# One padded layout of x, large products for V, H and the attention, and a chain over two pairs of batches

## What was changed

x comes in once, turned, in blocks of 64 columns of which 56 hold four channels and 8 are zero padding (512 KB a pair). H is two plain float32 products of 448 columns with weights scaled by the group norm; V is 16 products per pair with blocks of x as the stationary side, copied to `vs` by ScalarE; the attention is 32 products of `vs` with a block diagonal that holds two slots per row group. That block diagonal is filled by 8 DMAs per unit (a unit is two pairs) instead of four ScalarE copies per pair. The 64 energy products per pair write tiles of 28 partitions at 64c + 32b. The mixing is two accumulated products over the whole unit, which also drops the selection of diagonals. Layer norm and softmax run once per unit on 32 x 14 columns; the shift of the softmax moves from VectorE to GpSimd, the layer variance to ScalarE. The lag of the outputs is 7 steps (3 before).

```diff
-X_SLOTS = 10
...
+UNIT = 2
...
+X_SLOTS = 16
+V_SLOTS = 8
+W_SLOTS = 4
+RES_SLOTS = 4
+B_SLOTS = 16
+BD_SLOTS = 2
+O_LAG = 7
+STATS_LEAD = 5
...
+        xt = sb("xt", [P, X_SLOTS, COLS])
+        res = sb("res", [P, RES_SLOTS, 2 * HALF])
+        wts = sb("wts", [P, W_SLOTS, P + EMB])
+        ht = sb("ht", [P, 2, 2 * GROUPS, ROWS])
+        vs = sb("vs", [P, V_SLOTS, SETS, BLOCKS, EMB])
...
+        ps_h = psum("ps_h", [P, SIDES, 512])
+        ps_v = psum("ps_v", [P, SETS, BLOCKS * EMB])
+        ps_e = psum("ps_e", [P, 512])
         ps_m = psum("ps_m", [P, 512])
+        ps_o = psum("ps_o", [P, 2, 512])
...
+        def columns(q, at=0, n=COLS):
+            return xt[:, q % X_SLOTS, at:at + n]
+        def data_columns(q, j):
+            return columns(q, j * COLS // 2, COLS // 2).rearrange("p (g w) -> p g w", w=FOUR)[:, :, 0:DATA]
...
+            def store(q):
+                k = q % RES_SLOTS
+                sp.wait_ge(res_ready, 2 * (q + 1))
+                sp.dma_start(out_t[q], res[:, k]).then_inc(stored[k], DMA)
+            def move_attention(u):
+                k = u % BD_SLOTS
+                sp.wait_ge(att_t_ready, u + 1)
+                after(sp, o_mm, UNIT * (u - BD_SLOTS + 1))
+                for c in range(2):
+                    for b in range(SETS):
+                        for j in range(2):
+                            rows, to = FOUR * c + QUAD * b, FOUR * c + ROWS * j
+                            sp.dma_start(att_bd[to:to + ROWS, k, :, b, j],
+                                         att_t[rows:rows + ROWS, u % 2, :, BLOCKS * j:BLOCKS * (j + 1)]
+                                         ).then_inc(att_moved[k], DMA)
...
+            for q in STEPS:
+                o, u = q - O_LAG, (q - STATS_LEAD) // UNIT
                 if has(o):
+                    store(o)
                     if has(o + X_SLOTS):
+                        load(o + X_SLOTS)
+                if q % UNIT == 1 and unit(u):
+                    move_attention(u)
...
+            def softmax_shift(u):
+                pool.wait_ge(tmax_ready, u + 1)
+                after(pool, ex_ready, u)
+                nc.gpsimd.tensor_tensor(t3[:], t2[:], tmax[:].unsqueeze(2).to_broadcast([P, NB, SEQ]),
+                                        ALU.subtract).then_inc(t3_ready, 1)
...
+            def energies_out(q):
+                act.wait_ge(e_mm, q + 1)
+                after(act, mix_mm, (q // UNIT - 2) + 1)
+                nc.scalar.activation(en[:, q // UNIT % 2, q % UNIT].rearrange("p n s k -> p (n s k)"),
+                                     ps_e[:, 0:HALF], ACT.Copy).then_inc(en_ready, 1)
+            def h_out(q):
+                k = q % B_SLOTS
+                act.wait_ge(h_mm, q + 1)
+                act.wait_ge(h_bias_ready, groups(q))
+                after(act, e_mm, q - 1)
+                nc.scalar.activation(
+                    ht[:, q % 2].rearrange("p (y h) w -> p y (h w)", y=SIDES), ps_h[:, :, 0:HALF],
+                    ACT.Identity, bias=h_bias[:, k:k + 1], scale=gscale[:, k:k + 1]).then_inc(ht_ready, 1)
+            def v_out(q):
+                act.wait_ge(v_mm, SETS * (q + 1))
+                after(act, o_mm, q - V_SLOTS + 1)
+                nc.scalar.activation(vs[:, q % V_SLOTS].rearrange("p b i e -> p b (i e)"), ps_v[:],
+                                     ACT.Copy).then_inc(vs_ready, 1)
+            def scaled_weights(q):
...
+                nc.scalar.activation(wts[:, q % W_SLOTS], aw[:], ACT.Copy,
+                                     scale=gscale[:, k:k + 1]).then_inc(wts_ready, 1)
...
+            def result(q):
+                k = q % B_SLOTS
+                dve.wait_ge(o_mm, q + 1)
+                after(dve, stored[q % RES_SLOTS], fills(q - RES_SLOTS, RES_SLOTS))
+                for c in range(2):
+                    nc.vector.scalar_tensor_tensor(
+                        out=res[:, q % RES_SLOTS].rearrange("p (i c w) -> p i c w", c=2, w=DATA)[:, :, c],
+                        in0=ps_o[:, c, 0:HALF].rearrange("p (i w) -> p i w", w=DATA), scalar=o_bias[:, k:k + 1],
+                        in1=columns(q).rearrange("p (i c w) -> p i c w", c=2, w=FOUR)[:, :, c, 0:DATA],
+                        op0=ALU.add, op1=ALU.add).then_inc(res_ready, 1)
...
+            def v_rows(q):
+                pe.wait_ge(wts_ready, q + 1)
+                pe.wait_ge(xt_loaded[q % X_SLOTS], fills(q))
+                after(pe, vs_ready, q)
+                for i in range(BLOCKS):
+                    for b in range(SETS):
+                        v = nc.tensor.matmul(ps_v[:, b, i * EMB:(i + 1) * EMB],
+                                             columns(q, 2 * i * FOUR, 2 * FOUR)[batch(b)],
+                                             wts[batch(b), q % W_SLOTS, P:P + EMB], start=True, stop=True)
+                        if i == BLOCKS - 1:
+                            v.then_inc(v_mm, 1)
+            def outputs(q):
+                u = q // UNIT
+                pe.wait_ge(att_moved[u % BD_SLOTS], moves(u))
+                pe.wait_ge(vs_ready, q + 1)
+                after(pe, res_ready, 2 * q)
+                for i in range(BLOCKS):
+                    for c in range(2):
                         for b in range(SETS):
+                            rows = slice(FOUR * c, FOUR * c + DATA)
+                            o = nc.tensor.matmul(ps_o[batch(b), c, i * DATA:(i + 1) * DATA],
+                                                 vs[rows, q % V_SLOTS, b, i],
+                                                 att_bd[rows, u % BD_SLOTS, q % UNIT, b, :, i, 0:ROWS],
                                                  start=True, stop=True)
+                o.then_inc(o_mm, 1)
...
+            def mixing(u):
+                pe.wait_ge(en_ready, UNIT * (u + 1))
+                after(pe, cent_ready, u)
+                for s in range(PAIR):
+                    m = nc.tensor.matmul(mixed, part[f"mix{s}"],
+                                         en[:, u % 2, :, :, s].rearrange("p u n k -> p (u n) k"),
+                                         start=s == 0, stop=s == PAIR - 1)
+                m.then_inc(mix_mm, 1)
+            def h_columns(q):
+                pe.wait_ge(wts_ready, q + 1)
+                pe.wait_ge(xt_loaded[q % X_SLOTS], fills(q))
+                after(pe, ht_ready, q)
+                for j in range(SIDES):
+                    h = nc.tensor.matmul(ps_h[:, j, 0:HALF], wts[:, q % W_SLOTS, 0:P], data_columns(q, j),
+                                         start=True, stop=True)
+                h.then_inc(h_mm, 1)
+            def energies(q):
+                pe.wait_ge(ht_ready, q + 1)
+                after(pe, en_ready, q)
+                for j in range(2):
+                    for i in range(BLOCKS):
+                        for c in range(2):
+                            g, m = 2 * i + c, BLOCKS * j + i
+                            for b in range(SETS):
+                                at = FOUR * c + QUAD * b
+                                e = nc.tensor.matmul(ps_e[at:at + ROWS, m * ROWS:(m + 1) * ROWS],
+                                                     ht[batch(b), q % 2, 2 * g + j],
+                                                     columns(q, g * FOUR + j * ROWS, ROWS)[batch(b)],
+                                                     start=True, stop=True)
                 e.then_inc(e_mm, 1)
...
+            for q in STEPS:
+                u = q // UNIT - 1
+                if has(q):
+                    v_rows(q)
+                if has(q - O_LAG):
+                    outputs(q - O_LAG)
+                if q % UNIT == 1 and has(q + 3):
+                    group_means(q + 3)
+                if q % UNIT == 0 and has(q + 2):
+                    bias_products(q + 2)
+                if q % UNIT == 0 and unit(u):
+                    mixing(u)
+                if has(q + 1):
+                    h_columns(q + 1)
+                if has(q):
+                    energies(q)
...
+        turned = np.zeros((pairs, SETS * EMB, C * SEQ // data, FOUR), np.float32)
+        turned[..., 0:data] = x[c].transpose(0, 1, 4, 2, 3).reshape(pairs, SETS * EMB, C * SEQ // data, data)
+        cores.append({"in_x_t": turned.reshape(pairs, SETS * EMB, -1), "in_consts": consts})
```

More of the change, by code:

```diff
@@ L126, in conv_preact_kernel @@
-        ps_m = psum("ps_m", [P, 512])
[L127 to L133, removed]
+        gneg = sb("gneg", [P, B_SLOTS])
@@ new lines, in conv_preact_kernel @@
+        gscale = sb("gscale", [P, B_SLOTS])
+        gshift = sb("gshift", [P, B_SLOTS])
+        h_bias = sb("h_bias", [P, B_SLOTS])
+        o_bias = sb("o_bias", [P, B_SLOTS])
+        en = sb("en", [P, 2, UNIT, N, PAIR, SEQ])
+        esum = sb("esum", [P, NB])
+        cent = sb("cent", [P, NB, SEQ])
+        cg = sb("cg", [P, NB, SEQ])
+        sq = sb("sq", [P, NB, SEQ])
+        ssum = sb("ssum", [P, NB])
+        lve = sb("lve", [P, NB])
+        lln = sb("lln", [P, NB])
+        lrs0 = sb("lrs0", [P, NB])
```

(224 more changed lines are left out.)

617 lines of the change are left out of this document (146 added, 471 removed).

## The program it belongs to

```python
def reference(x, w_c, Wq, bq, Wk, bk, Wv, bv, ln_g, ln_b):   # x: (1024, 64, 14, 64) float32, names cut
    def _L0_conv_ref(x, ...):
        q = einsum('bcqd,ed->bcqe', x, Wq) + bq
        k = einsum('bcqd,ed->bcqe', x, Wk) + bk
        v = einsum('bcqd,ed->bcqe', x, Wv) + bv
        energy = einsum('bcqd,bckd->bcqk', q, k)              # 14 x 14 for each (b, c)
        energy1 = einsum('al,bclv->bcav', w_c, energy)        # mixed along the sequence
        energy1 = layernorm(energy1) * ln_g + ln_b            # over the last axis, 14 long
        att = softmax(energy1 / 8, axis=-1)
        return einsum('bcal,bclv->bcav', att, v)
    return x + _L0_conv_ref(_gn(x), ...)    # _gn: groups of 2 of the 64 embedding columns, per b
```

## Where the time went without the edit

| what | value |
|---|---|
| time, median of 3 runs | 590.74 us (589.22 to 591.97) |
| span of the profiled execution, slowest core | 590.8 us (cores 583.1 to 590.8) |
| busy TensorE products (PE) | 470.6 us, 80% |
| busy VectorE (DVE) | 529.7 us, 90% |
| busy ScalarE (ACT) | 476.9 us, 81% |
| busy GpSimd (POOL) | 396.2 us, 67% |
| mean DMA rate, share of the 16 engines busy (main queue) | 160 GB/s, 49.5% |
| issues per pair | xs 512 KB, xt 448 KB, out_t 448 KB |

### Its profile

One profiled execution on the slowest core, in us unless ns is written; L12 is line 12 of the kernel. 1 busy time (PEld: TensorE's weight loads), 2 busy tenths in 40 slices (PEclk: granted clock), 3 DMA queues, 4 the chain that ended last, 5 costly groups with the idle time before them and its releaser, 6 DMA issues. The chain is left out here.

```text
span 590.8 us, 27987 instructions; the slowest of 8 cores (583.1 to 590.8 us)
## 1 busy us (share of the span) xinstructions
PE 470.6 (80%) x11080; PEld 322.9 (55%) x11080; DVE 529.7 (90%) x1480; ACT 476.9 (81%) x961; POOL 396.2 (67%) x650
## 2 busy tenths in 40 slices
PE   1757698698888788888888888888887787988867
PEld 1545475465555555555555665555556555655544
DVE  4698889979999999999999999999899996999863
ACT  2568788788888888888888888888788886888873
POOL 5476747757677766776786677668667676677640
PEclk9979989989999999999999899999899997899998
DMA  8942665664454555445544544654554475531113
GB/s 232 314 166 63 169 146 157 162 185 152 161 199 150 172 176 193 140 165 199 182 147 168 197 150 160 189 171 162 165 187 148 164 187 138 171 133 65 50 50 124
DMA packets 28064, 94.69 MB, mean 160 GB/s; under 512 B 3104, under 2 KB 3232, under 8 KB 27936
## 3 DMA queue, kind: packets, MB, share of 16 engines
q1 hardware_dynamic: 27648, 92.29, 49.5%
q10 hardware_dynamic: 288, 0.62, 0.4%
HBM read 63.54 MB, written 29.36 MB: 157 GB/s over the span
## 5 line engine op out<-in xcount | busy, mean ns | idle before, releaser
L393 ACT ACTIVATE att_bd<-att_t 32x448 f32<-32x448 f32 x256 | 147.3, 575 | 46.9 <-DVE att_t L560 42.2
L291 POOL TENSOR_TENSOR att<-ex,rden_s 128x448 f32<-128x448 f32 x64 | 60.9, 952 | 114.0 <-DVE rden_s L545 114.0
L284 POOL TENSOR_TENSOR x_lo<-xt,x_hi 128x896 fp32r<-128x896 f32 x64 | 123.8, 1935 | 4.0 <-ACT x_hi L374 3.9
L763 PE MATMUL ps_z<-att_bd,xs 128*64 128x112 f32 x2048 | 118.2, 271 | 7.3 <-ACT att_bd L393 3.7
L763 PEld LDWEIGHTS ps_z<-att_bd,xs 128*64 128x64 f32 x2048 | 104.3, 143 | 31.3 <-ACT att_bd L393 27.8
L704 PEld LDWEIGHTS ps_e<-xt,ht 64*28 64x28 f32 x8192 | 75.5, 102 | 77.4 <-issue 73.6
L704 PE MATMUL ps_e<-xt,ht 64*28 64x28 f32 x8192 | 85.4, 195 | 33.6 <-issue 30.7
L345 ACT ACTIVATE ht<-ps_h,h_bias,gscale 128x448 f32<-128x448 f32 x128 | 91.6, 717 | 9.4 <-DVE h_bias L477 6.2
L353 ACT ACTIVATE znt<-ps_z,gshift,gscale 128x448 f32<-128x448 f32 x128 | 90.9, 711 | 4.3 <-PE ps_z L763 4.2
L452 DVE BATCH_NORM_STATS2 stats<-xt 128x6 f32<-128x448 f32 x128 | 79.0, 620 | 5.9 <-DMA xt<-in_x_t 5.9
L499 DVE TENSOR_TENSOR x_lo<-gneg,x_hi 128x1 fp32r<-128x1 f32 x64 | 79.7, 1246 | 1.2
(11 more groups left out here) (62 smaller groups left out, 844.3 us busy)
## 6 DMA issues: line engine op xcount, KB each, us to landing
xs<-in_x_rows SPq DMA_DIRECT2D x64, 512.0 KB, 6.7
xt<-in_x_t SPq DMA_DIRECT2D x64, 448.0 KB, 5.9
out_t<-res SPq DMA_DIRECT2D x64, 448.0 KB, 3.0
const<-in_consts ACTq DMA_DIRECT2D x1, 497.0 KB, 7.0
not_first<-in_not_first ACTq DMA_DIRECT2D x1, 112.0 KB, 9.2
```

The costliest lines, as they stand in the source:

```text
L284: nc.gpsimd.tensor_tensor(x_lo[:, p % 2, :, 0:COLS], xt[:, p % X_SLOTS], x_hi[:, p % 2, :, 0:COLS].bitcast(F32), ALU.subtract).then_inc(x_ ...
L291: nc.gpsimd.tensor_tensor(att[:, :, 0:ROWS].rearrange("p n (s k) -> p n s k", s=PAIR), ex[:].unsqueeze(2).to_broadcast([P, BG, PAIR, SEQ]) ...
L393: nc.scalar.activation(att_bd[q, :, r], att_t[q, :, 0:ROWS], ACT.Copy).then_inc(bd_ready, 1)
L763: z = nc.tensor.matmul(ps_z[j][lo:lo + Z_COLS, (g % GH) * GC:(g % GH + 1) * GC], xs[:, k, b, g, d:d + Z_COLS], att_bd[:, b * G + g].rearra ...
```

## A guess before measuring

VectorE bounds the kernel before, TensorE after: 64 steps of 7.35 us make 470 us, and about 45 us of ends give 515 us. The prediction was 512 us, 8 in 10 between 462 and 572.

## Measured

Run time went up by 9.3%.

The kernel became slower: 650.38 us (642.8 to 655.64, 4 runs) against 590.25 us, a ratio of 1.093 with a 95% interval of 1.082 to 1.103. The prediction was 512 us.

A forecast was written before the change was run, and what follows sets the result against it.

The forecast's parts named there:

- the 7.35 forecast: TensorE's steady step after the change: its products summed to 7.3 to 7.4 us, taken as 7.35 per step.
- VectorE bounds the kernel before and stops doing so: VectorE, busy 97.1 of 100 us mid-run before, was to fall from 8.28 to 5.5 to 6.4 us per pair.
- ScalarE to 3.9 where 4.5 to 5 was: ScalarE's work per pair: from 7.45 us to some 4.5 to 5, losing diagonal copies, gaining a V copy.
- GpSimd to 4.2 where 5 to 6 was: GpSimd's work per pair: takes the softmax shift and stays near 5 to 6 us.
- TensorE's products add up to 7.3 to 7.4 us per step: TensorE's step as the sum of H, mixing, energies, V, attention and small products: 7.3 to 7.4 us.
- V took 1.93 us where 1.7 was put: V on TensorE: 16 products of 64 columns with weights twice as wide, put at 1.7 us.
- the small products 0.47 where 0.25 was: The small products on TensorE, put at 0.25 us per step.
- H, mixing, attention and energies: TensorE terms per pair: H 1.85 us, mixing 0.92, attention's 32 products 1.3, energies 1.27, perhaps 1.4.
- 64 steps therefore take 470 us: The steady run on TensorE: 64 steps of 7.35 us make 470 us.
- filling and draining take about 45 us: The ends of the pipeline: about 45 us with the longer lag, against 42 us before.
- The way to slower that the prediction named: Attention blocks by DMA land late, TensorE waits 4 us per unit: step 9.3 us, about 640 us; slower had 0.13.
- the prediction was rounded down: The whole kernel's time: the terms gave 515 us, the prediction stated 512 us.

## Afterwards

### Why the prediction failed

The main cause is that TensorE ran out of instructions. The change takes work off VectorE, as forecast, but gives TensorE 468 records per pair of batches where it had 346, and TensorE is now the bound with no slack. Its instructions come in packets of 16 KB, 256 instructions each, and the products wait where the next packet is late: 312 of 318 gaps on the eight cores stand just where a new packet begins, and together they take 0.92 us per step. After gaps the granted clock falls from 2.4 to 1.2 GHz: in all 143 falls that the eight cores show between 60 us and the last 60 us, a gap stood in the 4 us before, which holds for only 39% of all moments there. The low clock lasts 2.22 us per step and costs about half of that, 1.1 us. In the steady part (pairs 11 to 59) the step is thus 9.31 us instead of the 7.35 forecast.

That this is the cause, and not the work, two runs show together. With half of the energy products left out, 340 records per pair, the kernel took 546.0 us. With the same products left in but streaming one column instead of 28, 468 records, it took 663.9 us: nearly the same arithmetic, 118 us apart. Not all of that is waiting: the thinned products took TensorE as long as full ones, 0.51 us per step or some 32 us. The other 86 us are mostly gaps and low clock (0.53 and 0.89 us per step). And with one of the two H products left out, which took 0.76 us of work from each step but only 4 of 468 records, the kernel still took 642.6 us.

Point by point:

- That VectorE bounds the kernel before and stops doing so: right. It fell from 529.7 to 313.7 us, 4.9 us per pair where 5.5 to 6.4 was forecast; ScalarE to 3.9 where 4.5 to 5 was, GpSimd to 4.2 where 5 to 6 was.
- That TensorE's products add up to 7.3 to 7.4 us per step: right as a sum of products, 7.16 us where nothing disturbed them, though in part by luck. V took 1.93 us where 1.7 was put, the small products 0.47 where 0.25 was; H, mixing, attention and energies each came out 0.1 to 0.2 us shorter than put, and the errors largely cancelled.
- That 64 steps therefore take 470 us: this is the step that failed. It took the sum of the products for the step, at full clock and with the instructions always there. The 63 steps from the first to the last pair took 561 us on the mean core, 8.9 each; in the steady part gaps and low clock took 2 us of each.
- That filling and draining take about 45 us: too small. They took 77 us, 27 at the start and 50 at the end where the kernel before had 19 and 25. At the end every unit waits for the eight DMAs that fill its block diagonal, 8.2 us one after the other; without these DMAs the end was 11 us shorter. That the outputs' lag of 7 steps instead of 3 makes up the rest is argued; no run shows it, nor what lengthened the start.
- The way to slower that the prediction named, attention blocks that land late by 4 us per unit and 640 us in all, came near in time but not in kind: TensorE waited for these DMAs only three times, all in the last 40 us, and without them the kernel still took 629.7 us. That forecast and result lie near each other here (640 and 650 us) is luck.

The trace of the kernel before already had the sign in its view of waits. Here TensorE's energies, 256 instructions in 1.27 us, waited 30.7 us, in 21 places, for nothing that the profile shows:

```profile
PE ps_e L704 <- issue: 30.7, 21, 3.6
```

Gaps at the start of a packet took 0.42 us of each step there. They mattered less, since VectorE was the bound and the mean granted clock was 0.965.

The missed 138 us are thus about 91 in the steps, from gaps and half clock, 32 at the ends (both on the mean core, 638.7 us in all), and some 15 because the median of the slowest core's times lies above the mean core and the prediction was rounded down.

That the kernel became slower, and did not only fail to gain, comes from both parts. On the mean core it lost 52 us (638.7 to 586.7): a step is 0.3 us longer (8.91 to 8.60 us over 63 steps, 19 us), the start 8 us and the end 25 us. The gain on VectorE bought nothing because the gaps and the half clock of the new bound took 2 us per step.

What delays a packet is settled only in part. A stretch of 256 instructions needed some 4 us for the next packet to be there in time: of 478 shorter stretches 296 were followed by a gap, of 344 longer ones 22. And the gap after a short stretch was 1.32 us on average where the DMA engines were over 40% busy at its start, 0.26 us elsewhere. With a fifth of the bytes gone (the moves of the attention, 224 of 1,184 KB per pair), the gaps fell only from 0.92 to 0.77 us, so the part of the data transfers stays open. Nor is it settled which gaps bring the half clock: of 318 gaps on the eight cores 144 were followed by a fall, 1.94 us long on average against 0.60 for the others. With one of the two H products left out the time at 1.2 GHz rose from 2.22 to 3.35 us per step, for a reason that no run shows.

### What to carry to other kernels

Count TensorE's instructions per step, not only its products' time: where a kernel issues many small float32 products (two records each, with two weight loads), look in the waits for "issue" and in the DMA queues for the instruction packets before giving that engine the bound. What hurt here was not the count alone but 256 instructions in a row that ran in less than 4 us. Work moved onto an engine that had slack also uncovers the stalls which the slack had hidden, and on TensorE they count twice, once as a gap and once as the half clock that follows. And price the end of a pipeline by itself: here, where the chain of one unit is no longer covered by others, it took 50 us instead of 25.

### What the runs showed of the hardware that was not expected

- With long products taken away the kernel hardly got faster: with 0.76 us less of H per step, the time at 1.2 GHz rose from 2.22 to 3.35 us per step and the step fell by 0.11 us only. In all seven profiles only the two levels 1.0 and 0.5 were granted. The Trainium skill ("TensorE: Matmul & The Clock Gate", Part 1) calls 1.2 GHz the default that activity releases; the trace agrees in one point, that the engine came back to 2.4 GHz, at 346.55 us, after a run of mixing and H products without a gap, and no run here shows that 1.2 GHz is the default.
- TensorE waited for its own instructions: 312 of 318 gaps stand where a new packet of 256 instructions begins, mostly after 256 instructions that had run in less than 4 us.
- A 64x28 float32 energy product takes nearly the same time with 1 column as with 28: 128 records in 1.18 us with half of them thin, 1.20 us with none, some 9 ns per record of a product.
- A DMA of 28 partitions from SBUF to SBUF, 56 KB in pieces of 1 KB, held its issuing queue for 0.81 us; eight of them 6.8 us, where a load of 512 KB was issued in 0.42 us when it had not to wait.
